# A graph layer on one core: block 2 joins blocks 0 and 1 for one unit, first tiles of h on VectorE, degree sums by ScalarE copies

## The diff under test

- Unit order: after (0,0) and (1,0) comes (2,0), so three blocks use the first pair of h; every later joint unit, and what is tied to it, stands one place later. Block 2 accumulates in banks 6 and 7. Loads of x after the first pairs come one unit later.
- The adjacency of (2,0) is added to block 2's total by a queued DMA after VectorE's additions (add_third), not by VectorE.
- The first two tiles of h are made by VectorE: max(x - mean, 0), then times rstd. ScalarE made them before. The rstd of pairs 2 and 3 is made as that of pair 1 was (variance on VectorE, power on GpSimd, offset on VectorE).
- For blocks 0 to 6 sum_degrees is gone from TensorE: ScalarE copies the four quarters of the partitions side by side, VectorE sums them, and ScalarE copies the columns back to the partitions. Block 7 keeps the matmul.
- The warm-up has ten matmuls, not nine, and reads 128 zeroed columns four times over in place of 512.

```diff
+WARM = 10
...
-    order = [(s % 2, s // 2) for s in range(2 * U - 4)] + [(q, u) for q in range(2) for u in range(U - 2, U)]
-    order += [(s // U, s % U) for s in range(2 * U, S)]
+    order = [(0, 0), (1, 0), (2, 0)] + [(s % 2, s // 2) for s in range(2, 2 * U - 4)]
+    order += [(q, u) for q in range(2) for u in range(U - 2, U)]
+    order += [(s // U, s % U) for s in range(2 * U + 1, S)]
+    first_unit_of = [min(s for s in range(S) if order[s][0] == q) for q in range(Q)]
     last_unit = [max(s for s in range(S) if order[s][0] == q) for q in range(Q)]
     PAIRS = T // 2
...
-    dma_from = [5, 9, 12, 16, 19, 23, 26, 30, 33, 36, 40, 43, 46, 50]
+    dma_from = [6, 10, 13, 17, 20, 24, 27, 31, 34, 37, 41, 44, 47, 52]
     pre = {q: [(q, u) for u in range(4)] for q in range(4, Q)}
-    pre_from = [(16 * (q - 1) + d, q, n) for q in pre for n, d in enumerate((2, 6, 10, 13))]
-    by_vector = [order[s] not in by_dma and order[s] not in pre.get(order[s][0], []) for s in range(S)]
+    pre_from = [(16 * (q - 1) + d, q, n) for q in pre for n, d in enumerate((4, 7, 10, 13) if q == 4 else (2, 6, 10, 13))]
+    by_vector = [order[s] != (2, 0) and order[s] not in by_dma and order[s] not in pre.get(order[s][0], []) for s in range(S)]
...
-    square_at = [(30, 31), (45, 49)] + [(o - 10, o - 9) for o in own_at[2:]]
-    move_at = [32, 50] + [o - 8 for o in own_at[2:]]
-    degrees_at = [w + 1 for w in weigh_at[:-1]]
-    product_at = [31, 46, 63, 75, 86] + [last_unit[q] + 3 for q in range(5, Q)]
-    fold_at = [30, 33, 50] + [last_unit[q] + 1 for q in range(3, Q - 1)]
+    square_at = [(31, 32), (45, 49)] + [(o - 10, o - 9) for o in own_at[2:]]
+    move_at = [33, 50] + [o - 8 for o in own_at[2:]]
+    product_at = [32, 46, 63, 75, 86] + [last_unit[q] + 3 for q in range(5, Q)]
+    fold_at = [31, 34, 52] + [last_unit[q] + 1 for q in range(3, Q - 1)]
...
+    gather_at = [r + 2 for r in runs_at]
+    columns_at = [r + 3 for r in runs_at]
+    spread_at = [r + 4 for r in runs_at]
+    norm_at = [0, 0, 0, 0] + [2 * p - 4 for p in range(4, PAIRS)]
+    make_at = [0, 2, 4] + [2 * p - 1 for p in range(3, PAIRS - 1)] + [2 * PAIRS - 4]
+    split_at = [0, 2, 4] + [2 * p for p in range(3, PAIRS - 1)] + [2 * PAIRS - 3]
...
-        MAIN = [[0, 1], [2, 3]]
+        MAIN = [[6, 7] if q == 2 else [2 * (q % 2), 2 * (q % 2) + 1] for q in range(Q)]
         SMALL = [4, 5]
         SUMMED = 7
...
-                if s in (2, 3, 4):
-                    load_x(s)
-                if s >= 7 and s % 2 == 1 and (s + 3) // 2 < PAIRS:
-                    load_x((s + 3) // 2)
+                if s in (3, 4, 5):
+                    load_x(s - 1)
+                if s >= 8 and s % 2 == 0 and (s + 2) // 2 < PAIRS:
+                    load_x((s + 2) // 2)
...
+            def add_third():
+                pool.wait_ge(s_add, vector_added[last_unit[2]])
+                pool.dma_start(total[:, 0, :, :], adj[2, 0, :, :, :], accum_op=ALU.add).then_inc(s_third, 16)
...
-            for n, cols in enumerate((slice(0, 1), slice(1, 2), slice(2, 4))):
+            for n, cols in enumerate((slice(0, 1), slice(1, 2), slice(2, 4), slice(4, 6), slice(6, 8))):
...
-                if n == 1:
-                    make_fold(1)
+            make_fold(1)
...
-                if p == 1:
-                    act.wait_ge(s_first, 3)
-                else:
-                    act.wait_ge(s_norm, p - 1)
+                if p < 4:
+                    act.wait_ge(s_first, p)
+                else:
+                    act.wait_ge(s_norm, p - 3)
+                if p >= 2:
                     act.wait_ge(s_hlo, p - 1)
                     if p == 2:
                         act.wait_ge(s_used, 1)
...
+            def gather_quarters(q):
+                act.wait_ge(s_part, q + 1)
+                if q >= 1:
+                    act.wait_ge(s_columns, q)
+                for n in range(4):
+                    nc.scalar.activation(quarters[:, n, :], part[32 * n:32 * n + 32, :], ACT.Copy).then_inc(s_gathered, 1)
+            def spread_columns(q):
+                act.wait_ge(s_columns, q + 1)
+                if q >= 1:
+                    act.wait_ge(s_deg, q)
+                for n in range(4):
+                    nc.scalar.activation(deg[32 * n:32 * n + 32, 2, :], columns[:, :, n], ACT.Copy).then_inc(s_spread, 1)
...
-            make_first_h()
             split_h(0)
...
+            def first_above_mean(a):
+                dve.wait_ge(s_mv, a + 1)
+                nc.vector.tensor_scalar(h_row[:, 0, a, :], x_sb[:, a, :], mv[:, a, 0:1], 0.0, ALU.subtract, ALU.max) \
+                  .then_inc(s_above, 1)
+            def first_h(a):
+                dve.wait_ge(s_above, a + 1)
+                dve.wait_ge(s_rstd, a + 1)
+                nc.vector.tensor_scalar(h_row[:, 0, a, :], h_row[:, 0, a, :], rstd[:, a:a + 1], None, ALU.mult) \
+                  .then_inc(s_h0, 1)
...
+                if q == 2:
+                    dve.wait_ge(s_third, 16)
...
+            def sum_columns(q):
+                dve.wait_ge(s_gathered, 4 * q + 4)
+                if q >= 1:
+                    dve.wait_ge(s_spread, 4 * q)
+                nc.vector.tensor_reduce(columns[:, :, :].rearrange("p t n -> p (t n)"),
+                                        quarters[:, :, :].rearrange("p n c -> p c n"), AX.X, ALU.add).then_inc(s_columns, 1)
             def degrees(q):
-                dve.wait_ge(s_summed, q + 1)
-                if q == 0:
-                    dve.wait_ge(s_quarter, 5)
+                dve.wait_ge(s_spread, 4 * q + 4)
+                nc.vector.tensor_scalar(deg[:, 0, :], deg[:, 2, :], DEG_EPS, None, ALU.add).then_inc(s_deg, 1)
+                dve.wait_ge(s_deg, q + 1)
+                nc.vector.reciprocal(deg[:, 1, :], deg[:, 0, :]).then_inc(s_rdeg, 1)
...
-            nc.vector.memset(p_hi[:, 0, :].bitcast(F32), 0.0).then_inc(s_warm, 1)
+            nc.vector.memset(p_hi[:, 0, 0:P].bitcast(F32), 0.0).then_inc(s_warm, 1)
...
             first_variances(slice(0, 1), 1)
+            first_above_mean(0)
             dve.wait_ge(s_x1, 16)
-            statistics((1,), 2)
+            nc.vector.bn_stats(stats[:, 1, :], x_sb[:, 1, :]).then_inc(s_stats, 1)
+            first_h(0)
+            dve.wait_ge(s_stats, 2)
+            nc.vector.bn_aggr(mv[:, 1, :], stats[:, 1, :]).then_inc(s_mv, 1)
             first_variances(slice(1, 2), 2)
-            first_offsets(slice(0, 1), 1)
-            first_offsets(slice(1, 2), 2)
+            first_above_mean(1)
+            first_h(1)
             pair_statistics(1)
             first_variances(slice(2, 4), 3)
             split_h(0)
             first_offsets(slice(2, 4), 3)
             split_unit(1)
             pair_statistics(2)
+            first_variances(slice(4, 6), 4)
+            split_h(1)
             split_unit(2)
-            split_h(1)
+            first_offsets(slice(4, 6), 4)
             pair_statistics(3)
+            first_variances(slice(6, 8), 5)
             for s in range(3, S):
-                if s < T and (s % 2 == 0 and s < T - 2 or s == T - 3):
+                if s <= T and order[s][0] == 0 and order[s][1] >= 2:
                     split_h(order[s][1])
                 split_unit(s)
+                if s == 3:
+                    first_offsets(slice(6, 8), 5)
...
-                if u == 0 and q >= 2:
+                if u == 0 and q >= 3:
...
-            def sum_degrees(q):
-                pe.wait_ge(s_part, q + 1)
-                if q == 0:
-                    pe.wait_ge(s_fold, 8)
-                else:
-                    pe.wait_ge(s_deg, 3 * q)
+            def sum_degrees():
+                pe.wait_ge(s_part, Q)
+                pe.wait_ge(s_fold, 8)
                 nc.tensor.matmul(banks[:, SUMMED, 0:R // 32], fold[:, :], part[:, :], start=True, stop=True) \
                   .then_inc(s_summed, 1)
...
-                nc.tensor.matmul(banks[:, SMALL[0], :], p_hi[:, 0, 0:P], p_hi[:, 0, :], start=True, stop=True)
+                nc.tensor.matmul(banks[:, SMALL[0], :], p_hi[:, 0, 0:P], p_hi[:, 0:1, 0:P].broadcast_to([P, UI, P]), start=True,
+                                 stop=True)
...
-                    if q < Q - 1 and s == degrees_at[q]:
-                        sum_degrees(q)
-            sum_degrees(Q - 1)
+            sum_degrees()
```

More of the change, by code:

```diff
@@ L19 @@
 UI = 4
-WARM = 9
+WARM = 10
 def gnn_layer(nc, x, adj, wn, ws, bn, bs, out):
@@ L65, in gnn_layer @@
     runs_at = [41, 61, 69, 78, 89, 100, 115]
-    norm_at = [0, 0, 1, 2] + [2 * p - 5 for p in range(4, PAIRS)]
-    make_at = [0, 2, 3] + [2 * p - 2 for p in range(3, PAIRS - 1)] + [2 * PAIRS - 5]
-    split_at = [0, 2, 3] + [2 * p - 1 for p in range(3, PAIRS - 1)] + [2 * PAIRS - 4]
+    gather_at = [r + 2 for r in runs_at]
[4 more added lines that the diff above has]
+    split_at = [0, 2, 4] + [2 * p for p in range(3, PAIRS - 1)] + [2 * PAIRS - 3]
     def low_place(q):
@@ L104, in gnn_layer @@
         picked = sb("picked", [P, UI, 4])
```

(75 more changed lines are left out.)

## What the kernel has to compute

```python
def _layernorm(x, axis=-1, eps=1e-05):
    m = jnp.mean(x, axis=axis, keepdims=True)
    v = jnp.var(x, axis=axis, keepdims=True)
    return (x - m) / jnp.sqrt(v + eps)
...
        deg = jnp.sum(adj, axis=1, keepdims=True) + 1e-05
        adj_norm = adj / deg
        h_neigh = adj_norm @ h
        out = h_neigh @ W_neigh.T + b_neigh + h @ W_self.T + b_self
        return jax.nn.relu(out)
    h = jnp.maximum(_layernorm(x, axis=-1), 0.0)
    x = x + _L0_gnn_ref(h, adj, L0_gnn_W_neigh, L0_gnn_b_neigh, L0_gnn_W_self, L0_gnn_b_self)
    return x
```

## The kernel as it stood

| | |
|---|---|
| median of 3 runs | 409.09 us (408.65 to 409.32) |
| profiled execution | 408.78 us |
| its span | 407.0 us |
| TensorE matmul, busy | 401.8 us (99%) |
| TensorE weight load, busy | 337.9 us (83%) |
| VectorE, busy | 358.7 us (88%) |
| ScalarE, busy | 257.1 us (63%) |
| GpSimd, busy | 78.1 us (19%) |
| chain that ended last | PE 98%, DMA 1%, DVE 1% |
| waits of TensorE, all of them | 1.5 us for the zeroed warm tile, 0.7 us for the first tile of h |
| granted TensorE clock | 1.0 throughout |
| VectorE busy, 20 to 60 us | 9.93 of each 10 us |
| VectorE busy, 80 to 120 us | all of it |

### Profiler output for the unedited kernel

How to read it: one execution, slowest core, us unless ns; L and a number is a source line. 1 busy time by engine, 2 the same in 40 slices (tenths; PEclk the granted TensorE clock), 3 DMA queues, 4 the chain that set the end, 5 groups by cost and what they waited for, 6 DMA issues and landing times.

```text
span 407.0 us, 5646 instructions
## 1 busy us (share of the span) xinstructions
PE 401.8 (99%) x1941; PEld 337.9 (83%) x1941; DVE 358.7 (88%) x478; ACT 257.1 (63%) x330; POOL 78.1 (19%) x111
## 2 busy tenths in 40 slices
PE   7999999999999999999999999999999999999997
PEld 4888888888888888888888888888888888888886
DVE  5899999999999699598899897699969898669983
ACT  5787666738932469435957775493885585388511
POOL 4567776500000021000010010001000100000000
PEclk9999999999999999999999999999999999999999
DMA  8998999988988579987679779667895798846121
GB/s 311 402 305 328 324 313 294 261 240 206 281 242 244 145 221 212 323 284 209 213 202 305 204 197 297 236 179 176 203 372 210 154 304 238 242 174 204 51 81 52
DMA packets 28652, 96.05 MB, mean 236 GB/s; under 512 B 3152, under 2 KB 4688, under 8 KB 28624
## 3 DMA queue, kind: packets, MB, share of 16 engines
q1 hardware_dynamic: 22720, 75.64, 52.2%
q0 software_dynamic: 5328, 19.40, 25.3%
q10 hardware_dynamic: 576, 0.66, 0.5%
HBM read 87.82 MB, written 4.19 MB: 226 GB/s over the span
## 4 chain that ended last, share of the span: by engine, by line
PE 98%; DMA 1%; DVE 1%; ACT 0%; issue 0%; DVEq 0%; POOL 0%; POOLq 0%
PE banks L662 79%; PE banks L714 6%; PE banks L736 5%; PE banks L679 2%; PE banks L678 2%; PE banks L680 2%; PE banks L639 1%; DMA x_sb<-x_in 1%; PE banks L694 0%; PE banks L695 0%; PE banks L696 0%; DVE x_sb L628 0%; PE banks L750 0%; PE banks L726 0%; PE banks L754 0%; ACT shared L311 0%
## 5 line engine op out<-in xcount | busy, mean ns | idle before, releaser
L430 DVE TENSOR_TENSOR adj_lo<-adj_raw,adj_hi 128x1024 fp32r<-128x1024 f32 x127 | 154.1, 1216 | 21.8 <-ACT adj_hi L308 21.4
L308 ACT ACTIVATE adj_hi<-adj_raw 128x1024 fp32r<-128x1024 f32 x127 | 134.0, 1060 | 53.4 <-PE banks L662 42.8
L662 PE MATMUL banks<-adj_hi,h_hi 128*128 128x512 f32 x472 | 127.8, 392 | 0.0
L662 PE MATMUL banks<-adj_hi,h_lo 128*128 128x512 f32 x472 | 126.3, 389 | 0.0
L662 PE MATMUL banks<-adj_lo,h_hi 128*128 128x512 f32 x472 | 126.1, 389 | 0.0
L446 DVE TENSOR_TENSOR total<-total,adj_raw 128x1024 f32<-128x1024 f32 x90 | 109.6, 1218 | 0.0
L342 ACT ACTIVATE ht<-shared 32x512 fp32r<-32x512 f32 x128 | 80.8, 631 | 43.6 <-DVE shared L505 24.7
L662 PEld LDWEIGHTS banks<-adj_hi,h_lo 128*128 128x128 f32 x472 | 88.6, 188 | 18.7
L662 PEld LDWEIGHTS banks<-adj_lo,h_hi 128*128 128x128 f32 x472 | 88.6, 188 | 18.4
L662 PEld LDWEIGHTS banks<-adj_hi,h_hi 128*128 128x128 f32 x472 | 87.1, 188 | 17.7 <-issue 0.5
L262 POOL DMA_DIRECT2D total<-adj_in x12 | 10.3, 860 | 119.1 <-PE banks L662 119.1
(11 more groups left out here) (74 smaller groups left out, 315.3 us busy)
## 6 DMA issues: line engine op xcount, KB each, us to landing
adj_raw<-adj_in SPq DMA_DIRECT2D x128, 512.0 KB, 5.3
total<-adj_in POOLq DMA_DIRECT2D x16, 512.0 KB, 5.4
shared<-adj_in POOLq DMA_DIRECT2D x14, 512.0 KB, 7.7
x_sb<-x_in SPq DMA_DIRECT2D x14, 256.0 KB, 7.1
x_sb<-shared POOLq DMA_DIRECT2D x7, 512.0 KB, 7.3
rows_out<-x_sb SPq DMA_DIRECT2D x7, 512.0 KB, 3.0
x_sb<-x_in ACTq DMA_DIRECT2D x1, 256.0 KB, 4.9
shared<-w_neigh SPq DMA_DIRECT2D x1, 256.0 KB, 6.2
```

The lines of the kernel that those rows point to most:

```text
L308: nc.scalar.activation(adj_hi[:, s % RING, :, :], adj_raw[:, s % RAW, :, :], ACT.Copy).then_inc(s_hi, 1)
L430: nc.vector.tensor_tensor(adj_lo[:, r, :, :], adj_raw[:, s % RAW, :, :], adj_hi[:, r, :, :].bitcast(F32), ALU.subtract).then_inc(s_lo, 1)
L662: done = nc.tensor.matmul(banks[:, MAIN[q % 2][k], :], m[:, j, k * P:(k + 1) * P], part[:, r, a, :], start=(j == 0 and stage == 0), stop=F ...
```

## On the chip

About level: a run takes 0.34% less time than it did.

The kernel after took 407.68 us (median of 7 runs, 407.16 to 408.07), the kernel before 408.65 us beside it (7 runs, 408.31 to 409.32): ratio 0.9966, 95% interval 0.9952 to 0.9979, so 0.9 to 2.0 us less. The two medians are 1.0 us apart; the 409.09 us in the table of the kernel before is the median of the first three of its seven runs, and against it the kernel after takes 1.4 us less. The profiled execution of the kernel after took 407.84 us, with a span of 406.0 us.

What follows compares the result with a forecast made beforehand. The prediction took TensorE to bound the kernel: 409.09 us, less 1.7 for seven fold matmuls and 0.1 for an earlier first matmul, gives 407.3 us, range 406.8 to 408.4.

Steps and rivals of the forecast that it cites:

- main term: On TensorE between two units: taking out the fold matmuls of blocks 0 to 6, 0.24 us each, saves 1.7 us.
- the copies replacing the folds stay off the path: On ScalarE (63% busy) and VectorE: results of the copies and small sum are wanted one or two units later, costing nothing.
- The forecast's way to the other side: Late adj_lo early, adj_hi delayed later: stalls of 0.4 us at start, 0.3 at each of seven blocks, 409.8 us; slower 0.06.
- The gain of 0.1 us at the start: First matmul: VectorE's h tile is ready near 5.4 us, but unit 0's load lands at 5.7, so 0.1 gained, not 0.5.
- 0.3 us of slack: At the first splits on VectorE: adj_lo of units 2 and 3 is ready some 0.3 us before TensorE wants it.
- the joined unit gains nothing by itself: Block 2's joined unit only moves a matmul forward; no gain alone, but it pays for VectorE's extra work before first splits.
- the h that the step names: All other h tiles get 2.7 us more from the joined unit, but TensorE waits for no h now.
- The forecast's premise: TensorE bounds the kernel: matmuls are 98% of the chain that ended last, and after its start it waits for no engine.

## Review

### Why the prediction was right, and where its steps were not

The forecast was 407.3 us, about 1.8 us less, in the range 406.8 to 408.4; measured were 407.68 us and 1.0 to 1.4 us less (medians; ratio 0.9966). Direction and main term hold. That the number came so near is in part luck: stalls of 1.03 us that the forecast put at nothing were partly made up by 0.57 us of waits that went away and that it had put at nothing too.

**The main cause: seven fold matmuls less on TensorE, the engine that bounds the kernel, in part eaten by stalls behind their replacement.** The forecast priced one of these small matmuls, which add up the degree sums, at 0.24 us and seven at 1.7. TensorE's intervals confirm it: from block 2's own product to block 7's the kernel before takes 177.11 us and the kernel after 175.88, five folds at 0.246 us, and every kernel tried has one of these two numbers, by whether it has the folds. But with the folds put back into the kernel after, the ratio was 0.9982 (0.9969 to 0.9994), not 0.9966: the whole exchange is worth about 0.65 us, not 1.7. The two intervals overlap; the traces of these two kernels have 0.70 us for it.

**The step that failed was that the copies replacing the folds stay off the path.** It was argued from ScalarE's 63% busy and from results wanted later. But ScalarE takes its work in order, and at one place it has no slack: only after block 1's weighing can it take block 2's product, for which it had idled 7 us, and TensorE has one unit left. There the first four copies stood for 0.93 us ahead of the next adj_hi, the second four for 0.90 us a few units on; TensorE stood still with 0.55 us recorded as waiting for adj_hi, and its interval from block 1's weighing to block 2's own product was 1.03 us longer than without this stall (22.97 against 21.94). Moving block 1's copies and sum ahead of the product, into ScalarE's idle time, removed all of it: that kernel took 406.33 us, ratio 0.9931, by the ratios 1.4 us less than the kernel after. In the traces 1.03 us of this come from this place (21.94 us is what the kernels with folds take here, 22.19, less one fold), and about 0.4 us from a luckier start of the execution traced. So the degree change costs TensorE nothing if placed there, and 1.72 less 1.03 is 0.69 us, near the 0.65 measured. The average share of busy time hid the one place without slack. The forecast's way to the other side had stalls of 0.3 us at each of seven blocks and 0.4 us at the start; the 0.4 at the start came, the others came at one block alone and larger. By the Trainium skill, page "VectorE: DVE Perf Modes", section "The TRN2 errata — SBUF-src ops pay a fixed extra latency per instruction", a ScalarE operation within SBUF takes 224 cycles at 1.2 GHz beside one for each element; an estimate from it is 0.80 us for four copies of 16 elements and 0.76 us for four of 4. The trace has 0.93 and 0.90 us, 16 and 18% more and nearly the same for both sizes, so it agrees that these copies are nearly all fixed cost.

**The gain of 0.1 us at the start was mis-sized, and it hardly matters.** The forecast held that the load of unit 0, landing 4.5 us after its issue, would bind. That load landed after 4.0 us in this execution, and VectorE's tile gave a first matmul at 5.49 us, not 5.98; run again, the same kernel had it at 6.03 us, released by the load. Over all kernels traced the first matmul stands at 5.34 to 6.03 us with VectorE's tile (six executions) and at 5.77 to 6.08 us with ScalarE's (five), so the gain lies between 0 and 0.5 us by the load. It was given back: the joined unit's adj_lo, which VectorE made after a wait of 0.33 us for a load of x and behind the second pair of h, was 0.39 us late; the forecast had seen 0.3 us of slack. With that unit split ahead of the pair the wait was gone (fifth unit at 17.71 us, not 17.93, despite a first matmul 0.24 us later). VectorE's tiles and the ten short warm matmuls alone, in the old order, gave ratio 1.0005: no gain that can be measured.

**That the joined unit gains nothing by itself failed too, though not by the h that the step names.** The joined unit with its shifted places and the short warm matmuls, without VectorE's tiles and with the folds on TensorE, gave ratio 0.9985 (0.9974 to 0.9997), about 0.6 us. The trace has 0.57 us less between block 0's weighing and block 2's own product (77.76 us before, 77.19 there). The same 0.57 us leave when only three queued DMAs and a fold are moved, or only the store of block 0, though as times these two showed nothing clear of noise (ratios 0.9992 and 0.9994). Before, GpSimd issued three additions of 512 KB within 1.1 us; the last, needed before block 0 could be stored, landed 11.6 us after its issue, the queue that also loads the adjacency stood 10.6 us behind that store, and ScalarE then idled 5.0 us for a load. With that addition sent alone it landed after 6.5 us, and the queue stood 6.1 us. The forecast's premise, that TensorE waits for nothing after its start, came from a list of named waits; 0.2 us at 171 us and 0.3 us before block 1's weighing were in the spacing of its matmuls, without a name.

The account from trace to trace: folds -1.72, stalls behind the copies +1.03, waits behind the load queue -0.57, first matmul -0.49, more waits before block 0's own product +0.84 (113.23 against 112.39; 0.50 of it at the joined unit's adj_lo and the group behind it); together -0.91 us. The execution of the kernel before that was traced was a favourable one: of five traces in the old order it reached block 0's own product first (118.37 us, the others 118.62 to 119.41), and of the three with the early store it lost least behind it. So the start and the load queue are known less well than the folds and the copies, whose terms repeat within 0.1 us in every trace that has them.

**Open.** Five builds with the joined order had standard deviations of 0.27 to 0.37 us, five in the old order 0.56 to 0.85. (The kernel before had 0.38 in its first seven runs.) Moving three DMAs and a fold alone narrowed it only to 0.56, the store alone to 0.60, so the order has a part. Which waits vary can't be told for sure from one trace for each kernel, but two show up. In the three kernels traced with the old places and the early store (the kernel before, the one with only the degree sums changed, and the one with only VectorE's tiles), TensorE is 0.2, 0.7 and 0.8 us late near 171 us, after the load queue stood 10.6, 11.6 and 11.4 us; no other trace has this. And two of the old order's show TensorE 0.5 to 0.6 us late near 13 us for the second pair of h. Whether the joined unit itself adds to the mean (0.9985 against 0.9992 for the three DMAs and the fold) is within the intervals. Kernels were run on more than one chip, each with the kernel before beside it, so they are compared by ratio.

### What to carry to other kernels

When an instruction moves from the full engine to one that is 63% busy, look at the place where it lands: which in-order instruction comes behind it, and how much slack that one has there; the same copies cost 1.03 us behind the product and nothing in the idle time ahead of it. Keep a store that waits for a slow addition from standing ahead of loads in one queue, and don't send that addition in a burst with others. On a saturated engine compare starts at landmarks between two traces: unnamed waits of 0.2 us show there and in no list of waits.

### What the hardware showed beyond what was expected

- A float32 matmul of 16 columns, two instructions in the trace, between 512-column ones cost 0.246 us. Their own distance to the next group was only 0.14 us; the group behind them took 1.01 us to the next in place of 0.91. By the Trainium skill, page "TensorE: Matmul & The Clock Gate", section "Back-to-back issue gap", an isolated matmul of 1 to 64 columns takes about 60 cycles; two at 2.4 GHz, the level that the granted clock of 1.0 stands for, would be an estimate of 0.05 us. The measurement is five times that in this place, between groups with weight loads and with the group behind it delayed, and it decides.
- The first load of 512 KB, issued at 1.2 us in every kernel, landed 3.8 to 4.8 us later in the eleven executions traced, 4.0 and 4.8 us in two of the same kernel. A forecast of 0.1 us at the start can't be tested against that by one trace.
- ScalarE's copies of 32 partitions by 4 elements took 0.90 us for four, those by 16 elements 0.93 us.
